# Two layers of attention beside experts on eight cores: one clamp moved from VectorE to GpSimd, and the loops in a new order

## The chip, the cores and the metric

The kernel runs on all 8 cores of one Trainium2 chip. The metric is the device time in microseconds of the slowest core. Each core takes one half of the rows of one of the four sequences, with no traffic between cores; keys and values of the whole sequence are made on both cores of a pair.

## The reference, cut to what matters

Two layers. In each, attention and a mixture of experts read the same normalised x, and the experts' output gates the attention's. Layer 0's experts clamp both halves of their inner product:

```python
xn = layernorm(x)
gu = einsum('th,ehn->ten', xn, gate_up_proj) + gate_up_bias   # 8 experts, I = 256
gate = minimum(gu[..., :I], 7.0)
up = clip(gu[..., I:], -7.0, 7.0)
act = (up + 1.0) * gate * sigmoid(1.702 * gate)
down = einsum('tei,eih->teh', act, down_proj) + down_bias     # top 2, weighted
x = x + attention0(xn) * silu(moe0)      # 16 heads of 8, block-causal, 4 x 512 tokens
xn = layernorm(x)
x = x + attention1(xn) * silu(moe1)      # 16 heads of 64, relative bias; 15 experts, top 3, and a shared one
```

## The kernel before, in words

Every engine has its program written out by hand, in order; semaphores tie them together. Products that need float32's precision are made of three float16 passes (`three_passes`, L114 to L117): high by high, low by high, high by low. The high part is a ScalarE copy, the low part a subtraction on VectorE or GpSimd.

Front of layer 0: VectorE takes the statistics of x (L144, L147), GpSimd raises the variance to -0.5 (L168), VectorE normalises (L154), TensorE transposes (L173), ScalarE keeps the high half (L187) and VectorE the low half (L159). The first projection weights are split on the way, high on ScalarE (L324), low on VectorE (L329, L331), ahead of the normalisation. TensorE runs matmuls on zeros (`keep_busy`, L124) in its waits: 20 and then 8 before the transposes.

Layer 0's main loop goes over four quads of four heads. A quad has six rounds of raw scores for the maxima (`tensor_maxima`, L450 to L459; `vector_maxima`, L473 and L477; a last tile's maximum is joined by `vector_lone`, L488), one step that turns the maxima into rows (`tensor_rows`, L498, L500; ScalarE keeps them, L506), six rounds of transposed scores (L518) and exps (L531), and three weighted sums (L547), then copied (L557), turned (L562) and normalised (L568, L570). Maxima run one quad ahead.

Beside each quad go four units of the experts, two an expert: TensorE makes the gate half and the up half (`tensor_part`), VectorE adds the bias and limits the gate (L639), ScalarE takes the tanh (L655) and the scaled up half (L648), VectorE clamps the up half in place (L660) and joins tanh and gate (`vector_glu`, L665), GpSimd multiplies both (`gpsimd_hidden`, L673; the last unit is VectorE's, L681), TensorE makes the down product (L700), VectorE accumulates (L714). The gate and up halves have one bank of PSUM each, so a gate half waits for the gate before to be read, an up half for the up before. The clamp is this:

```python
def vector_clamp(dve, u):
    dve.wait_ge(s["up_done"], u + 1)
    nc.vector.tensor_scalar(up[:, u % 3, :], up[:, u % 3, :], (LIMIT + 1) / 2,
                            (1 - LIMIT) / 2, ALU.min, ALU.max).then_inc(s["up_ready"], 1)
```

GpSimd also splits the expert weights (L613) and layer 1's projection weights (`gpsimd_late`, L1885), ScalarE giving the high parts (L609, L1876). Both free slots of three-slot rings, which the SP queue refills in one order: w_gu and w_late loads alternate.

At the end of layer 0 come the last weighted sum, its turn, the last down product, the projection (L794, L800) and the update.

Layer 1 goes over eight pairs of heads: keys and queries (high and low), maxima (L1216, L1219, L1230), a row of them (L1238, L1246), transposed scores (L1258 to L1273) in two ticks, exp (L1282), its high part on ScalarE (L1288) and low part on GpSimd (L1295), weighted sums (L1319 to L1323), and two experts (L1394, L1408). The order of its ticks is a loop of conditions on t.

Of the kernel before, what the change touches and what calls it, by code (L numbers as in the profile page):

```python
# [25 lines left out]
NT = S // P  # L26
NO = OWN // P
H = 16
D0, D1 = C // H, 64
G = 4  # L30
NG0 = H // G
# [11 lines left out]
BUSY = (20, 4, 9, 13, 2, 11)  # L43
# [539 lines left out]
def experts0(nc, m, xh, xl, w, gu_split, cw, acc, bank, route, maxima_taken,  # L583
# [121 lines left out]
    def vector_accumulate(dve, e):  # L705
# [7 lines left out]
        for t in range(NT):  # L713
# [6 lines left out]
            "scalar_tanh": scalar_tanh, "vector_clamp": vector_clamp, "vector_glu": vector_glu,  # L720
# [32 lines left out]
def layer0(nc, m, k, x, w, loaded, later, const_parts):  # L753
# [3 lines left out]
    with ExitStack() as ctx:  # L757
# [51 lines left out]
        def _(pe):  # L809
# [4 lines left out]
            keep_busy(nc, k["idle"], bank[:, 0, :], 8)  # L814
# [60 lines left out]
            for quad in range(0, NG0 + 1):  # L875
                maxima(quad + 1, 0)
                weighted(quad - 1, 2)
# [3 lines left out]
                turned(quad - 1)  # L881
                transposed(quad, 1)
                maxima(quad + 1, 1)
                route_turn(quad)
                part(quad, 1, 0)
                part(quad, 1, 1)
                maxima(quad + 1, 2)
                transposed(quad, 2)
                down(quad - 1, 1)
                part(quad, 2, 0)  # L890
                maxima(quad + 1, 3)
                route_bias(quad)
                transposed(quad, 3)
                weighted(quad, 0)
                part(quad, 2, 1)
                transposed(quad, 4)
                maxima(quad + 1, 4)
                weighted(quad, 1)
                part(quad, 3, 0)
# [3 lines left out]
                down(quad, 0)  # L903
                rows(quad + 1)
# [7 lines left out]
        def _(dve):  # L912
# [4 lines left out]
            proj["vector_weights"](dve)  # L917
# [3 lines left out]
            norm["vector_norm"](dve)  # L921
            norm["vector_low"](dve)
# [29 lines left out]
            def clamp(q, n):  # L952
                if 0 <= q < NG0:
                    moe["vector_clamp"](dve, 4 * q + n)

# [12 lines left out]
            for quad in range(0, NG0 + 1):  # L968
                glu(quad - 1, 3)
                clamp(quad - 1, 3)  # L970
                accumulate(quad - 1, 0)
                maxima(quad + 1, 0)
                gate(quad, 0)
                normalise(quad - 1)
                maxima(quad + 1, 1)
                clamp(quad, 0)
                gate(quad, 1)
                maxima(quad + 1, 2)
                glu(quad, 0)
                lone(quad + 1, 2)  # L980
                accumulate(quad - 1, 1)
                maxima(quad + 1, 3)
                gate(quad, 2)
                route_acc(quad)
                clamp(quad, 1)
                glu(quad, 1)
                maxima(quad + 1, 4)
                gate(quad, 3)
                glu(quad, 2)
                maxima(quad + 1, 5)  # L990
                lone(quad + 1, 5)
                clamp(quad, 2)
# [10 lines left out]
        def _(act):  # L1003
# [52 lines left out]
            for quad in range(0, NG0 + 1):  # L1056
                tanh(quad - 1, 3)
                exp(quad - 1, 5)
                rows(quad)
                kept(quad - 1)  # L1060
                late(quad - 1, 3)
                exp(quad, 0)
                up(quad, 0)
                exp(quad, 1)
                split(quad - 1, 1)
                route_turn(quad)
                late(quad, 0)
                up(quad, 1)
                tanh(quad, 0)
                exp(quad, 2)  # L1070
                split(quad, 0)
                late(quad, 1)
                tanh(quad, 1)
                exp(quad, 3)
                tanh(quad, 2)
                late(quad, 2)
                up(quad, 2)
                exp(quad, 4)
                up(quad, 3)
# [5 lines left out]
        def _(pool):  # L1085
# [21 lines left out]
            for t in range(ROUNDS):  # L1107
                if split_at(t) is not None:
                    moe["gpsimd_split"](pool, split_at(t))
            def hidden(q, n):  # L1110
# [11 lines left out]
            for quad in range(-1, NG0):  # L1122
                hidden(quad, 1)
                late(quad, 0)
                late(quad, 1)
                late(quad, 2)
                split(quad, 0)
# [292 lines left out]
def layer1(nc, m, k, x, w, loaded, han, e1_dram, proj_dram, out_dram):  # L1420
# [5 lines left out]
    with ExitStack() as ctx:  # L1426
# [39 lines left out]
        TICKS = H  # L1466

# [6 lines left out]

        def turn_at(t):

            return (t - 3) // 2 if t % 2 == 1 and t >= 3 else None

        def value_at(t):

            return NT + (t - 3) // 2 if t in (3, 5, 7, 9) else None
# [50 lines left out]
        def _(pe):  # L1532
# [18 lines left out]
            for t in range(TICKS + 1):  # L1551
                p, u = divmod(t, 2)
                if t == 0:
                    att["tensor_transposed"](pe, t)
                if u == 0 and 1 <= p < NK:
                    if p == 1:
                        pe.wait_ge(g["v_done"], 3)
                    if turn_at(t - 1) is not None:
                        pe.wait_ge(g["zts_ready"], turn_at(t - 1) + 1)
                    att["tensor_row"](pe, p)  # L1560
                if t + 2 < TICKS:
                    att["tensor_maxima"](pe, t + 2)
                if u == 0 and p + 2 < NK:
                    if p == 1:
                        pe.wait_ge(route["acc_ready"], 1)
                    if value_at(t - 1) is not None:
                        pe.wait_ge(g["v_done"], value_at(t - 1) + 1)
                    att["tensor_keys"](pe, p + 2)
                if u == 1 and p + 2 < NK:
                    if p == 0:  # L1570
                        pe.wait_ge(g["v_done"], 3)
                    att["tensor_queries"](pe, p + 2)
                if value_at(t) is not None:
                    pe.wait_ge(att["k_done"], min(p + 3, NK))
                    tensor_values(pe, value_at(t))
                if t == TICKS - 2:
                    tensor_out(pe, 0, 3)
                if 0 < t < TICKS:
                    att["tensor_transposed"](pe, t)
                if t == TICKS - 1:  # L1580
                    tensor_out(pe, 3, NK - 3)
                if u == 0:
                    if t == 0:
                        pe.wait_ge(att["row_kept"], 1)
                        tensor_values(pe, 2)
                        pe.wait_ge(g["v_done"], 2)
                        tensor_values(pe, 3)
                    if p >= 1:
                        moe["tensor_down"](pe, p - 1)
                else:  # L1590
                    if t == 1:
                        pe.wait_ge(att["k_done"], 3)
                        route["tensor_turn"](pe)
                    if turn_at(t) is not None:
                        tensor_turn(pe, turn_at(t))
                    moe["tensor_up"](pe, p)
                    if t == 1:
                        route["tensor_bias"](pe)
                if t >= 1:
                    att["tensor_weighted"](pe, t - 1)  # L1600
# [11 lines left out]
        def _(dve):  # L1612
# [20 lines left out]
            for t in range(TICKS + 1):  # L1633
# [368 lines left out]
```

## Time and profile before

| | |
|---|---|
| time, median of 3 runs | 205.26 us (205.15 to 205.26) |
| the profiled execution's own time | 205.22 us |
| its span, slowest core (core 7) | 203.4 us |
| spans of the eight cores | 200.4 to 203.4 us |
| TensorE busy | 187.0 us, 92% |
| VectorE busy | 147.1 us, 72% |
| ScalarE busy | 119.3 us, 59% |
| GpSimd busy | 92.1 us, 45% |

A profile shows one execution on the slowest core. Its times are from the first instruction of that core; the time of the run is some 2 us longer. PE is TensorE (PEld its weight loads), DVE VectorE, ACT ScalarE, POOL GpSimd, SP the queue of loads. A busy TensorE is not TensorE at its peak: it overlaps matmuls, and their ends are modelled. The busy share of the whole span is a mean over stages: layer 0's loop runs from 33 to 101 us, layer 1's from 124 to 195, and each has its own limit.

### The profile page before, as it was taken

Reading aid. Unit: us, or ns where it says so; the run is one execution under the profiler, and the core shown is the slowest. Engines: PE = TensorE matmul, PEld = TensorE weight load, DVE = VectorE, ACT = ScalarE, POOL = GpSimd, SP = SyncE. Lnnn points to the kernel's source line nnn. Section 1 sums busy time; section 2 is a strip of 40 time slices with the busy share of each in tenths; the row PEclk is TensorE's granted clock in tenths of the full one; section 3 lists DMA queues with packets and bytes.
Section 4 is the critical chain, followed back from the end, with each engine's and each line's share of the span. In section 5 each row is a group of like instructions: output and inputs, shape, how many; then the busy total and the mean of one; then the engine's idle time right before and its main releaser. Section 6 shows DMA issues by size and latency. Waiting matters only on the chain. (4 is left out here: it accounts for less than half of the span.)

```text
span 203.4 us, 4557 instructions; the slowest of 8 cores (200.4 to 203.4 us)
## 1 busy us (share of the span) xinstructions
PE 187.0 (92%) x1775; PEld 109.5 (54%) x1775; DVE 147.1 (72%) x315; ACT 119.3 (59%) x201; POOL 92.1 (45%) x107
## 2 busy tenths in 40 slices
PE   7999999998899889899878889799999999999992
PEld 2444233336355452654664443477676677768881
DVE  0745788999999999986858479867668585663342
ACT  2234333975878586599520156575968778586550
POOL 8490211058527723965610401454547373565730
PEclk9997999999999999999999999999999999999998
DMA  4982998103110300200000680000000000000000
GB/s 150 174 325 50 155 266 204 58 3 100 31 55 21 90 23 0 58 23 2 19 3 0 174 342 3 0 0 5 0 3 3 2 3 0 3 0 3 3 0 26
DMA packets 11348, 12.11 MB, mean 60 GB/s; under 512 B 632, under 2 KB 9128, under 8 KB 11200
## 3 DMA queue, kind: packets, MB, share of 16 engines
q1 hardware_dynamic: 11184, 11.55, 21.0%
q8 instruction: 14, 0.23, 0.5%
q10 hardware_dynamic: 144, 0.28, 0.4%
q14 instruction: 6, 0.05, 0.1%
HBM read 11.66 MB, written 0.17 MB: 58 GB/s over the span
## 5 line engine op out<-in xcount | busy, mean ns | idle before, releaser
L1295 POOL TENSOR_TENSOR a_pl<-a_p,a_ph 128x1024 f16<-128x1024 f32 (+1 forms) x16 | 33.6, 2099 | 34.5 <-ACT a_ph L1288 34.5
L673 POOL TENSOR_TENSOR e_hid<-e_th,e_up 128x512 f32<-128x512 f32 x15 | 20.6, 1373 | 27.6 <-DVE e_th L665 17.6
L124 PE MATMUL bank<-idle 128*128 128x512 f16 x88 | 25.7, 427 | 2.2 <-POOL idle L1086 1.3
L1282 ACT ACTIVATE a_p<-bank 128x1024 f32<-128x1024 f32 x16 | 16.4, 1024 | 14.6 <-PE bank L1273 11.0
L531 ACT ACTIVATE a_pt<-bank 128x1024 f32<-128x1024 f32 (+2 forms) x24 | 21.1, 879 | 1.9 <-PE bank L518 1.7
L1230 DVE TENSOR_REDUCE a_mx<-bank 128x2 f16<-128x1024 f32 x16 | 19.6, 1226 | 1.0 <-PE bank L1219 0.3
L477 DVE TENSOR_REDUCE a_top<-bank 128x2 f16<-128x384 f32 (+2 forms) x24 | 19.0, 819 | 0.8 <-PE bank L450 0.5
L613 POOL TENSOR_TENSOR w_gul<-w_gu,w_guh 128x512 f16<-128x512 f32 x8 | 9.2, 1154 | 17.6 <-ACT w_guh L609 17.6
L700 PE MATMUL bank<-w_down,e_hid 128*128 128x128 f32 x128 | 16.4, 281 | 0.8 <-issue 0.8
L1288 ACT ACTIVATE a_ph<-a_p 128x1024 f16<-128x1024 f32 x16 | 16.9, 1056 | 0.3
L124 PEld LDWEIGHTS bank<-idle 128*128 128x128 f16 x88 | 9.2, 107 | 14.4 <-issue 6.6
L700 PEld LDWEIGHTS bank<-w_down,e_hid 128*128 128x128 f32 x128 | 14.9, 191 | 2.2 <-issue 1.9
L1408 DVE SCALAR_TENSOR_TENSOR acc<-bank,cw,acc 128x128 f32<-128x128 f32 x32 | 9.8, 347 | 8.2 <-PE bank L1394 7.9
L1319 PE MATMUL bank<-v_parts,a_pl 128*128 128x65 f16 x128 | 13.4, 193 | 0.0
L1321 PE MATMUL bank<-v_parts,a_ph 128*128 128x64 f16 x128 | 13.4, 195 | 0.0
L648 ACT ACTIVATE e_up<-bank,e_upb 128x512 f32<-128x512 f32 x16 | 10.9, 683 | 4.2 <-PE bank L117 4.2
L1323 PE MATMUL bank<-v_parts,a_ph 128*128 128x65 f16 x128 | 13.4, 192 | 0.0
L639 DVE TENSOR_SCALAR e_gate<-bank,more 128x512 f32<-128x512 f32 x16 | 11.8, 739 | 2.0 <-PE bank L117 2.0
L114 PE MATMUL bank<-xh,w_guh 128*128 128x512 f16 x32 | 12.3, 385 | 0.9 <-DVE e_gate L639 0.5
L665 DVE SCALAR_TENSOR_TENSOR e_th<-e_th,e_gate 128x512 f32<-128x512 f32 x16 | 11.8, 738 | 1.4 <-ACT e_th L655 1.4
L1246 DVE CAST a_negs<-bank 128x256 f16<-128x256 f32 x8 | 3.4, 424 | 13.0 <-PE bank L1238 13.0
L117 PE MATMUL bank<-xl,w_guh 128*128 128x512 f16 x32 | 12.2, 380 | 0.0
(204 smaller groups left out, 481.7 us busy)
## 6 DMA issues: line engine op xcount, KB each, us to landing
han<-rb_scratch SPq DMA_DIRECT2D x3, 1024.0 KB, 13.0
w_gu<-in_gu SPq DMA_DIRECT2D x8, 256.0 KB, 7.3
w_e<-in_e SPq DMA_DIRECT2D x4, 512.0 KB, 8.0
w_late<-in_late SPq DMA_DIRECT2D x16, 96.0 KB, 2.0
w_down<-in_down SPq DMA_DIRECT2D x1, 1024.0 KB, 10.8
more<-in_more SPq DMA_DIRECT2D x1, 553.0 KB, 6.0
w_proj<-in_proj SPq DMA_DIRECT2D x1, 512.0 KB, 8.9
first<-in_first ACTq DMA_DIRECT2D x1, 269.5 KB, 4.5
```

Source lines behind the costliest of these rows:

```text
L124: nc.tensor.matmul(out, idle[:, 0:P], idle[:], start=True, stop=True)
L477: ins = nc.vector.reduce_max(top[:, g % 2, i, 64 * pair:64 * pair + 64:32], smax[:, :, at:at + SEEN[i]], AXX)
L531: nc.scalar.activation(pt[:, c % 3, 2 * pair:2 * pair + 2, 0:w], st[:, :, 0:w], ACT.Exp, scale=scale).then_inc(s["exp_done"], 1)
L673: nc.gpsimd.tensor_tensor(hid[:, u % 4, :], th[:, u % 3, :], up[:, u % 3, :], ALU.mult).then_inc(s["hid_done"], 1)
L700: ins = nc.tensor.matmul(out[:, i * C:(i + 1) * C], hid[:, (2 * e + half) % 4, i * P:(i + 1) * P], w["down"][:, e, half, :], start=half == ...
L1230: nc.vector.reduce_max(mx[:, p % 2, i, 0:P:D1], smax[:], AXX).then_inc(s["max_taken"], 1)
L1282: nc.scalar.activation(p32[:, t % 2], st[:], ACT.Exp).then_inc(s["exp_done"], 1)
L1288: nc.scalar.activation(ph[:, t % 2], p32[:, t % 2], ACT.Copy).then_inc(s["hi_ready"], 1)
L1295: nc.gpsimd.tensor_tensor(pl[:, t % 2, some], p32[:, t % 2, some], ph[:, t % 2, some], ALU.subtract).then_inc(s["lo_ready"], 1)
L1319: nc.tensor.matmul(ob, pl[:, t % 2, j, cols], v1[:, ch, 2 * p + j, 0:DV], start=(ch, j, i) == (0, 0, 0), stop=False)
L1321: nc.tensor.matmul(ob[:, 0:D1], ph[:, t % 2, j, cols], v1[:, ch, 2 * p + j, DV:], start=False, stop=False)
L1323: ins = nc.tensor.matmul(ob, ph[:, t % 2, j, cols], v1[:, ch, 2 * p + j, 0:DV], start=False, stop=(ch, j, i) == (NT - 1, 1, NO - 1))
```

## The change

The clamp goes to GpSimd, at its own places in GpSimd's order. Layer 0's loops on all four engines, and layer 1's, are written in a new order; the idle matmuls before the first transposes go from 20 and 8 to 14 and 5; VectorE splits the first weights behind the normalisation, not ahead of it. Nothing else that is computed changes. In layer 1, pairs run from the second tick of one pair to the first of the next, and the maxima of a pair's first tick are made half a pair earlier.

```diff
-BUSY = (20, 4, 9, 13, 2, 11)
+BUSY = (14, 4, 9, 13, 2, 11)
...
-    def vector_clamp(dve, u):
-        dve.wait_ge(s["up_done"], u + 1)
-        nc.vector.tensor_scalar(up[:, u % 3, :], up[:, u % 3, :], (LIMIT + 1) / 2,
+    def gpsimd_clamp(pool, u):
+        pool.wait_ge(s["up_done"], u + 1)
+        nc.gpsimd.tensor_scalar(up[:, u % 3, :], up[:, u % 3, :], (LIMIT + 1) / 2,
...
-            keep_busy(nc, k["idle"], bank[:, 0, :], 8)
+            keep_busy(nc, k["idle"], bank[:, 0, :], 5)
...
-            proj["vector_weights"](dve)
...
             norm["vector_norm"](dve)
+            proj["vector_weights"](dve)
             norm["vector_low"](dve)
```

TensorE's quad in layer 0, after (before, `rows(quad + 1)` and `down(quad, 0)` closed the loop, `maxima(quad + 1, 0)` opened it, `turned` stood behind the first parts and `part(quad, 2, 1)` and `part(quad, 3, 0)` each stood one weighted sum later):

```python
for quad in range(-1, NG0 + 1):
    down(quad - 1, 0); rows(quad); weighted(quad - 1, 2); route_turn(quad + 1)
    maxima(quad + 1, 0); transposed(quad, 0); part(quad, 0, 0); part(quad, 0, 1)
    transposed(quad, 1); maxima(quad + 1, 1); turned(quad - 1)
    part(quad, 1, 0); part(quad, 1, 1); maxima(quad + 1, 2); route_bias(quad)
    transposed(quad, 2); down(quad - 1, 1); part(quad, 2, 0); part(quad, 2, 1)
    transposed(quad, 3); maxima(quad + 1, 3); weighted(quad, 0); part(quad, 3, 0)
    maxima(quad + 1, 4); transposed(quad, 4); weighted(quad, 1); part(quad, 3, 1)
    maxima(quad + 1, 5); transposed(quad, 5)
```

The diff of GpSimd's loop in layer 0, whole:

```diff
-            for quad in range(-1, NG0):
+            for quad in range(0, NG0 + 1):
+                clamp(quad - 1, 3)
+                hidden(quad - 1, 3)
+                split(quad - 1, 1)
+                clamp(quad, 0)
+                clamp(quad, 1)
+                late(quad - 1, 2)
+                split(quad, 0)
+                hidden(quad, 0)
+                late(quad - 1, 3)
+                clamp(quad, 2)
                 hidden(quad, 1)
                 late(quad, 0)
+                hidden(quad, 2)
                 late(quad, 1)
-                late(quad, 2)
-                split(quad, 0)
-                hidden(quad, 2)
-                late(quad, 3)
-                hidden(quad, 3)
-                split(quad, 1)
-                hidden(quad + 1, 0)
```

VectorE's quad in layer 0, after; its gates, glu steps and accumulations are now one index behind the maxima:

```python
for quad in range(0, NG0 + 2):
    normalise(quad - 2); gate(quad - 1, 1); maxima(quad, 2); glu(quad - 1, 0)
    route_acc(quad - 1); accumulate(quad - 2, 1); gate(quad - 1, 2); maxima(quad, 3)
    glu(quad - 1, 1); lone(quad, 2); maxima(quad, 4); gate(quad - 1, 3)
    maxima(quad, 5); lone(quad, 5); glu(quad - 1, 2); glu(quad - 1, 3)
    accumulate(quad - 1, 0); maxima(quad + 1, 0); gate(quad, 0); maxima(quad + 1, 1)
```

TensorE's pair in layer 1, after (before: row, maxima, keys, transposed, down, weighted, then maxima, queries, values, transposed, turn, up, weighted); ScalarE's new order there has `turned` ahead of the second `high_p`:

```python
for pair in range(-1, NK + 1):
    queries(pair + 2); maxima(pair + 1, 1); made_values(pair); weighted(pair - 1, 1)
    transposed(pair, 1); route_turn(pair); out(pair - 1, 3, NK - 3); up(pair)
    turn(pair - 1); route_bias(pair); maxima(pair + 2, 0); weighted(pair, 0)
    row(pair + 1); keys(pair + 3); out(pair + 1, 0, 3); first_values(pair + 1)
    transposed(pair + 1, 0); down(pair)
```

## Rows read from the trace of the kernel before

**Rows 1.** Spans and granted clock of the cores.
```profile
core 3: 201.7 us, clock 0.999
...
core 7: 203.4 us, clock 0.988
```

**Rows 2.** TensorE by stretch, core 7 and then core 4: us, busy (instructions), granted clock, DMA share, GB/s.
```profile
17.00:19.00 2.00, 2.00 (x9) 0.62 0.04 8
...
102.00:104.00 2.00, 2.00 (x11) 0.50 0.00 0
```

**Rows 3.** Busy time by stretch, core 7: stretch, PE, PEld, DVE, ACT, POOL, clock, DMA.
```profile
33.20:48.70 15.50, 14.19 (x111) 6.84 (x111) 14.44 (x23) 11.81 (x20) 5.63 (x6) 1.00 0.24 76
48.70:66.90 18.20, 16.79 (x143) 8.70 (x143) 18.13 (x34) 12.84 (x22) 10.21 (x10) 1.00 0.17 52
...
85.10:100.90 15.80, 15.76 (x149) 8.88 (x149) 12.53 (x25) 12.29 (x21) 10.19 (x10) 1.00 0.07 19
...
123.70:133.70 10.00, 8.57 (x93) 5.21 (x94) 8.49 (x20) 6.65 (x11) 2.69 (x3) 1.00 0.01 2
...
142.80:186.30 43.50, 43.48 (x588) 31.13 (x585) 28.47 (x56) 32.09 (x52) 24.45 (x15) 1.00 0.01 2
```

**Rows 4.** VectorE: the clamps' group from 48.7 to 66.9, then its timeline.
```profile
L660 DVE TENSOR_SCALAR e_up<-e_up 128x512 f32<-128x512 f32 x5 | 3.4, 686 | 0.0
...
66.00 0.89 DVE L488 TENSOR_TENSOR a_top<-a_tile,a_lone 128x2 f16<-128x2 f32 x1
66.81 0.41 DVE L660 TENSOR_SCALAR e_up<-e_up 128x512 f32<-128x512 f32 x1
...
67.74 1.49 DVE L660 TENSOR_SCALAR e_up<-e_up 128x512 f32<-128x512 f32 x1
```

**Rows 5.** GpSimd's timeline of the same time: start us, us, instruction.
```profile
65.71 1.15 POOL L613 TENSOR_TENSOR w_gul<-w_gu,w_guh 128x512 f16<-128x512 f32 x1
67.30 1.65 POOL L673 TENSOR_TENSOR e_hid<-e_th,e_up 128x512 f32<-128x512 f32 x1 [0.43 <-DVE e_up L660]
```

**Rows 6.** GpSimd's groups by form: count, busy us, mean ns, idle before.
```profile
L673 POOL TENSOR_TENSOR e_hid<-e_th,e_up 128x512 f32<-128x512 f32 x15 | 20.6, 1373 | 27.6 <-DVE e_th L665 17.6 <-DVE e_up L660 9.0 <-PE bank L700 1.0
...
L1755 POOL CAST r_parts<-r_tab 16x384 f16<-16x384 f32 x1 | 0.5, 497 | 0.0
...
L617 POOL TENSOR_SCALAR e_upb<-more 128x16 f32<-128x16 f32 x1 | 0.2, 203 | 0.0
```

**Rows 7.** The timeline at the end of layer 0, VectorE and then TensorE.
```profile
99.82 1.50 DVE L660 TENSOR_SCALAR e_up<-e_up 128x512 f32<-128x512 f32 x1
...
100.05 0.90 PE L547 MATMUL bank<-a_pt,v 128*32 128x257 f32 x24
101.70 0.66 PE L562 MATMUL bank<-first,a_ot 128*128 128x128 f32 x4 [0.75 <-ACT a_ot L557]
103.17 2.02 PE L700 MATMUL bank<-w_down,e_hid 128*128 128x128 f32 x16 [0.81 <-issue]
```

**Rows 8.** The timeline of the front, and the same power in layer 1.
```profile
6.53 0.95 DVE L329 TENSOR_TENSOR p_wl<-first,p_wh 128x768 f16<-128x768 f32 x1
6.71 1.65 POOL L168 TENSOR_TENSOR n_rstd<-n_var,n_power 128x4 f32<-128x4 f32 x1 [1.35 <-DVE n_var L149]
...
8.40 1.12 DVE L154 TENSOR_SCALAR n_xn<-x,n_mv,n_rstd 128x128 f32<-128x128 f32 x4 [0.65 <-POOL n_rstd L168]
...
10.07 0.58 PEld L173 LDWEIGHTS bank<-first,n_xn 128*128 128x128 f32 x4
...
12.31 0.10 PEld L117 LDWEIGHTS bank<-xl,p_wh 128*128 128x128 f16 x1 [0.20 <-DVE xl L159]
...
111.92 1.02 POOL L168 TENSOR_TENSOR n_rstd<-n_var,n_power 128x4 f32<-128x4 f32 x1 [1.57 <-DVE n_var L149]
```

**Rows 9.** TensorE's row matmuls of layer 1's second and third pair.
```profile
133.70 0.27 PE L1238 MATMUL bank<-moved,a_mx 128*128 128x128 f16 x2
...
142.78 0.27 PE L1238 MATMUL bank<-moved,a_mx 128*128 128x128 f16 x2
```

More of the change, by code:

```diff
@@ L873, in route_bias @@
                     route["tensor_bias"](pe)
-            for quad in range(0, NG0 + 1):
+            for quad in range(-1, NG0 + 1):
+                down(quad - 1, 0)
+                rows(quad)
+                weighted(quad - 1, 2)
+                route_turn(quad + 1)
                 maxima(quad + 1, 0)
-                weighted(quad - 1, 2)
                 transposed(quad, 0)
@@ L887, in _ @@
                 maxima(quad + 1, 2)
+                route_bias(quad)
                 transposed(quad, 2)
@@ L966, in accumulate @@
                     moe["vector_accumulate"](dve, 2 * q + n)
-            for quad in range(0, NG0 + 1):
+            for quad in range(0, NG0 + 2):
+                normalise(quad - 2)
+                gate(quad - 1, 1)
+                maxima(quad, 2)
+                glu(quad - 1, 0)
+                route_acc(quad - 1)
+                accumulate(quad - 2, 1)
+                gate(quad - 1, 2)
+                maxima(quad, 3)
+                glu(quad - 1, 1)
+                lone(quad, 2)
+                maxima(quad, 4)
+                gate(quad - 1, 3)
+                maxima(quad, 5)
+                lone(quad, 5)
+                glu(quad - 1, 2)
                 glu(quad - 1, 3)
-                clamp(quad - 1, 3)
                 accumulate(quad - 1, 0)
@@ new lines, in weighted, with out @@
+            def weighted(p, u):
+                if 0 <= p < NK and 2 * p + u < H - 1:
+                    att["tensor_weighted"](pe, 2 * p + u)
+            def out(p, first, last):
+                if p == NK - 1:
+                    tensor_out(pe, first, last)
+            for pair in range(-1, NK + 1):
+                queries(pair + 2)
+                maxima(pair + 1, 1)
+                made_values(pair)
+                weighted(pair - 1, 1)
+                transposed(pair, 1)
+                route_turn(pair)
+                out(pair - 1, 3, NK - 3)
+                up(pair)
+                turn(pair - 1)
+                route_bias(pair)
+                maxima(pair + 2, 0)
+                weighted(pair, 0)
+                row(pair + 1)
+                keys(pair + 3)
+                out(pair + 1, 0, 3)
+                first_values(pair + 1)
+                transposed(pair + 1, 0)
+                down(pair)
@@ new lines, in _ @@
+            for pair in range(-1, 7):
+                row(pair + 1)
+                maxima(pair + 2, 0)
+                second_value(pair + 1)
+                route_top(pair + 1)
+                keys(pair + 3)
+                accumulate(pair)
+                maxima(pair + 2, 1)
+                third_value(pair + 1)
+                queries(pair + 3)
+                normalise(pair)
+                route_acc(pair + 1)
+                made_values(pair + 1)
+            att["vector_low"](dve)
@@ new lines, in _ @@
+            for pair in range(-2, NK + 1):
+                high_p(pair - 1, 0)
+                route_turn(pair - 1)
+                first_value(pair + 2, 2)
+                queries(pair + 1)
+                made_values(pair - 1)
+                exp(pair - 1, 1)
+                turned(pair - 2)
+                high_p(pair - 1, 1)
+                relu(pair - 1)
+                split(pair)
+                keys(pair + 2)
+                first_value(pair, 3)
+                exp(pair, 0)
@@ L1729, in _, with low, split @@
             moe["gpsimd_split"](pool, 0)
-            for t in range(TICKS):
-                att["gpsimd_low"](pool, t)
-                if t % 2 == 1 and t // 2 + 1 < NK:
-                    moe["gpsimd_split"](pool, t // 2 + 1)
+            def low(p, u):
+                if 0 <= p < NK:
+                    att["gpsimd_low"](pool, 2 * p + u)
+            def split(p):
+                if 1 <= p < NK:
+                    moe["gpsimd_split"](pool, p)
+            for pair in range(-1, 7):
+                low(pair + 1, 0)
+                low(pair + 1, 1)
+                split(pair + 2)
 def relative_tables(nc, m, rb, rb_scratch):
```

283 lines of the change are left out of this document (132 added, 151 removed).

## The prediction, made before the change was run

> **What bounds the kernel now.** I read the cores first. The profiled run took 205.22 us; its slowest core spans 203.4 us, so 1.8 us lie outside the span. Core 7 is slowest because its TensorE clock was granted at about half speed between 17 and 21 us; core 3, without that, ends at 201.7 [rows 1, 2]. All terms below are for core 7 and are taken off 205.22, which is 0.04 under the median of the three runs, 205.26. A measurement of this kernel can tell about 0.2% (0.4 us) from no change.
>
> Then the busy time by stretch [rows 3]. In a middle quad of layer 0 (48.7 to 66.9 us, and the next, which repeats it) VectorE is busy 18.13 of 18.20 us, TensorE 16.79, GpSimd 10.21: VectorE sets the pace. In quad 0 (33.2 to 48.7) TensorE is busy 14.19 of 15.5, in the last quad 15.76 of 15.8: that one is TensorE's already. In layer 1's steady stretch (142.8 to 186.3) TensorE is busy 43.48 of 43.5. There a new order can gain nothing.
>
> Last, the instructions of VectorE and GpSimd around 67 us [rows 4, 5]. An undisturbed clamp takes 0.41 us (66.81). The clamp at 67.74 takes 1.49: it ends only when GpSimd's hidden product (67.30 to 68.95) is done. The tiny maximum at 66.00 takes 0.89 and ends as GpSimd's split (65.71 to 66.86) does. So the two engines block each other, and the clamp costs more than its work.
>
> **The parts and their prices.**
>
> Clamp off VectorE. A middle quad has four, and the clamps in that stretch average 0.69 [rows 4]: 2.7 us. The 18.13 of VectorE become 15.4, under TensorE's 16.8. So TensorE is next, and a middle quad can't fall under 16.8. I laid the new order out by hand for one such quad with durations from these rows: TensorE's steps add up to 16.4 with handoffs; VectorE's fit between them; every wait that I followed (gate before the next gate half, taken maxima before the next maxima, exps before the next transposed scores, GpSimd's products before each down) is met 0.3 us or more ahead. I take 16.8: 1.4 a quad, two quads, 2.8. Bounds: 0 (the order waits as long elsewhere) and 3.6 (16.4).
>
> Quad 0: its idle TensorE time is 1.3 [rows 3]. The router's transposes now fill the wait for the first kept rows. I take 0.9, bounds 0 and 1.3. The last quad: 0.1.
>
> Clamp onto GpSimd. No row shows this operation at this size. Lower bound: a one-input cast of 384 elements takes 0.50 and a two-operator tensor_scalar of 16 elements 0.20, so some 0.8 ns an element and 0.6 us for 512. Upper bound: the two-input product of 512 elements, 1.37 [rows 6]. It is nearest the cast in inputs and the tensor_scalar in form; I take 0.6. Four make GpSimd 12.6 of 16.8 us, with the upper bound 15.7. Either way it is covered by TensorE, if it isn't late. What queues behind a waiting clamp are the hidden products, the weight splits and the late splits; what waits for these are the downs, the next expert's gate half and the SP queue's loads of w_late and w_gu. In my layout the products for the first down of a quad are ready 1.1 us early, the split over 3. With 1.37 that 1.1 shrinks to a few tenths. The late splits move about half a quad back; the SP queue's load of the last gate weights, behind them in its queue, still lands about a quad early.
>
> GpSimd prices can also be weighed by a page. The Trainium skill, GPSIMD Engine Reference, section Elementwise, side-by-side cycle accounting, gives some 2.6 cycles an element for two-input work and about one for bodies of up to two operations; by the one an estimate is 0.65 us, by the other 1.3, and the sum stays the same with either.
>
> End of layer 0. After the last weighted sum (100.05, ends 100.9) TensorE turns it at 101.70, but the last down starts at 103.17: VectorE comes late to the last unit's product, through the blocked clamp at 99.82 [rows 7]. Without it the last down follows the turn at 102.3: 0.85. The last clamp on GpSimd has 1.5 us of room. Bounds 0 and 0.9.
>
> Front. The rstd power on GpSimd takes 1.65 us beside VectorE's split of the first weights (6.53 to 7.48), but 1.02 in layer 1 where nothing runs beside it [rows 8]. With the split behind the normalisation it is 0.63 earlier. The nine idle matmuls removed held the transposes until 10.07 though xn was ready at 9.52. Now, worked out with these durations: rstd 7.73, xn 8.9, weights split until 10.1 (0.95 and a smaller one) in the time in which VectorE waits for the high half, low half until 10.8; the first product with the low half goes from 12.31 to about 10.85. I take 1.5. On other cores I find 0.5 to 1.7 (those that wait longest for x gain least), so bounds 0.5 and 1.7. The price of the new place is that the weights are now later than the high half by 0.4: it is in the sum.
>
> Layer 1. The steady pair keeps its matmuls and its 9.08 us (133.70 to 142.78) [rows 9]: 0, bounds -0.3 and +0.3 for all of it. Up to the second pair's row matmul at 133.70 TensorE is busy only 8.57 of 10.0 us [rows 3, 9]. The new order puts maxima, keys and values ahead of the first transposed scores. Followed, the second pair's transposed scores start at 133.5 in place of 135.1. I take 1.3, bounds 0 and 1.7. At the end ScalarE now copies the turned piece ahead of the last high half: 0.3 lost, bounds 0 and 0.4.
>
> Sum: 1.5 + 0.9 + 2.8 + 0.1 + 0.85 + 1.3 - 0.3 = 7.15, so 205.22 - 7.15 = 198.1 us.
>
> **Rivals.**
>
> Port. GpSimd holds what VectorE needs for more of the time: 12.6 us of a shorter quad against 10.2. Four glu steps and two maxima a quad read two SBUF tiles, as the blocked one of 66.00 did (0.89 us for two elements). If each meets a GpSimd instruction three times in four and waits half of 1.2 us, that is 2.7 a quad; VectorE's other work is 15.4, less the 0.7 that the row of 66.00 waits today 14.7, so it is back at 17.4. Against it: TensorE's order gives VectorE 2 us of slack, and blocked time is partly its waiting time. A middle quad gains 0.8 in place of 1.4, quad 0 0.5: the sum falls by 1.6 to 5.55, and the time is 199.7. The Trainium skill warns of just this in Perfetto Trace Analysis, section Optimizing Scalar/DVE Operations: VectorE and GpSimd share an SBUF read port, so that moving work between the two might not help. The row of 67.74 agrees that they exclude each other.
>
> Order. The layer 0 loops stay at 18.2 because another wait of the new order takes the place, at the one-bank gate and up tiles above all. Only front, end and layer 1 gain: 205.22 - 3.35 = 201.9. The 100% busy VectorE speaks against it.
>
> Slower. A GpSimd clamp is dearer than any elementwise row: the power costs 1.02 us for 4 elements, so GpSimd has slow operations. GpSimd's quad is 10.2 plus four clamps; from 2.0 us a clamp it passes today's 18.2, and from about 2.3 it eats the other gains too. At 3.0 us a quad is 22.2, 4 longer, over three and a half quads 14, less 3.35: 216. The cast and tensor_scalar rows speak against it, as min and max are as simple.
>
> Clock. A half-speed stretch costs its core 1.5 to 2 us: core 7 at 17 to 21, core 4 at 102 to 104 [rows 2]. TensorE had run many tiny or few matmuls before each. With nine idle matmuls fewer one core may get two of them, +1.8: 199.9; with a shorter gap at the end of layer 0 the slowest may lose one: 196.3. Both are ends of the forecast's own case.
>
> **Chances.** Forecast 0.62, port 0.18, order 0.11, slower 0.05; 0.03 for a layer 1 order that gives back 0.6 us a pair (eight pairs, 198.1 + 4.8 = 202.9); 0.01 for gains and losses that cancel. The range for 8 in 10 takes the forecast's case from 196.0 (the upper bounds of quads and layer 1) over the port case and up to 201.0, just short of the order case, so that 0.2 is left out above. Faster by over 0.2% are the first three and the fifth, 0.94; within 0.2%: 0.01; slower: 0.05.
>
> **What would show it.** Right: no clamp on VectorE; GpSimd tensor_scalar of 128x512 about 0.6 us each; the first row matmuls of quads 1, 2 and 3 about 16.8 us apart in place of 18.2; VectorE with idle time that TensorE ends; layer 0's first power 1.02; last down within 1.5 us of the last weighted sum; pairs of layer 1 still 9.1 apart, the second starting about 1.5 earlier relative to the first maxima. Wrong: quads 18 us apart, glu steps of over 1 us in most places, GpSimd clamps over 2 us, or longer pairs in layer 1.

## The result, and the profile after

The kernel after takes 194.97 us, median, where the one before takes 205.22: a ratio of 0.951, 95% interval 0.948 to 0.954. The forecast was 198.1, with a range from 196.0 to 201.0; the gain is some 3 us larger than forecast and 1.0 us outside the range. The profiled execution took 195.06 us, its slowest core spans 193.3. Executions over 1.5% above the fastest of the same kernel count as slow (one of the four of the kernel after, 197.61), and the ratios leave them out.

The cores of the kernel after, to be set beside [rows 1]:

```profile
core 0: 191.7 us, clock 0.999
core 1: 193.3 us, clock 0.996
core 2: 193.1 us, clock 0.990
...
core 7: 191.5 us, clock 0.996
```

Core 1 is the slowest, because x lands late there: its first statistics of x start at 6.15 us, on core 7 at 4.35. Core 2 has a half-speed stretch in the front (clock 0.54 from 15 to 18 us).

The busy time by stretch of the kernel after, core 1, as in [rows 3] (stretch, PE, PEld, DVE, ACT, POOL, clock, DMA): quad 0, the two middle quads, the last quad, and layer 1 from its second row matmul to its last.

```profile
31.30:45.40 14.10, 14.10 (x111) 6.91 (x112) 12.95 (x20) 11.93 (x20) 6.42 (x7) 1.00 0.55 128
45.40:61.20 15.80, 15.80 (x145) 8.62 (x144) 15.59 (x30) 12.58 (x23) 12.57 (x14) 1.00 0.21 60
61.20:77.00 15.80, 15.80 (x146) 8.61 (x144) 15.56 (x30) 12.61 (x23) 12.59 (x14) 1.00 0.16 43
77.00:93.60 16.60, 15.85 (x152) 8.84 (x149) 10.90 (x25) 12.38 (x23) 14.88 (x16) 1.00 0.09 25
...
124.00:176.00 52.00, 51.48 (x698) 36.96 (x696) 33.87 (x68) 37.55 (x63) 29.34 (x18) 1.00 0.01 2
```

A middle quad went from 18.20 to 15.8 us, and TensorE has no gap left in it. The point that matters is in the count: it runs the same matmuls as in [rows 3] (143 there, 145 and 146 here: the cut of the stretch), yet its busy time fell from 16.79 to 15.80.

The timeline of TensorE shows how that can be (kernel after, core 1: start us, us, instruction):

```profile
61.21 0.38 PE L498 MATMUL bank<-q,moved 128*128 128x512 f16 x1
...
65.38 0.38 PE L114 MATMUL bank<-xh,w_guh 128*128 128x512 f16 x1
65.59 0.38 PE L115 MATMUL bank<-xh,w_gul 128*128 128x512 f16 x1
65.81 0.38 PE L117 MATMUL bank<-xl,w_guh 128*128 128x512 f16 x1
66.03 0.38 PE L114 MATMUL bank<-xh,w_guh 128*128 128x512 f16 x1
...
76.99 0.38 PE L498 MATMUL bank<-q,moved 128*128 128x512 f16 x1
```

A matmul of 512 columns is on record for 0.38 us, but the next one starts 0.22 after it. In an unbroken run only the 0.22 count. The last one ahead of a wait counts with its whole 0.38, so a wait behind such a matmul turns 0.16 us of waiting into busy time, and a shorter one is not seen at all. Where the matmul that waits could have run beside the one ahead of it, more is hidden. The same matmuls of the old order, in the kernel before (core 7) and in the one with the clamp alone (core 1, its run is below), show it:

```profile
52.61 0.39 PE L518 MATMUL bank<-a_qm,k 32*128 32x512 f16 x2
53.33 0.36 PE L450 MATMUL bank<-k,q 32*128 32x448 f16 x2 [0.33 <-DVE a_top L477]
...
54.07 0.38 PE L114 MATMUL bank<-xh,w_guh 128*128 128x512 f16 x1 [0.24 <-DVE e_gate L639]
```
```profile
65.89 0.39 PE L518 MATMUL bank<-a_qm,k 32*128 32x512 f16 x2
65.90 0.36 PE L450 MATMUL bank<-k,q 32*128 32x448 f16 x2
...
66.28 0.38 PE L114 MATMUL bank<-xh,w_guh 128*128 128x512 f16 x1
```

From the first to the last of these it is 1.46 us before and 0.39 where nothing waits: 1.07 of waiting, of which the profile shows 0.33 + 0.24 as idle.

VectorE and GpSimd in a middle quad (groups by form, 45.4 to 61.2: count, busy us, mean ns):

```profile
L665 DVE SCALAR_TENSOR_TENSOR e_th<-e_th,e_gate 128x512 f32<-128x512 f32 x5 | 4.1, 832 | 0.0
...
L488 DVE TENSOR_TENSOR a_top<-a_tile,a_lone 128x2 f16<-128x2 f32 x2 | 0.3, 161 | 0.0
```
```profile
L673 POOL TENSOR_TENSOR e_hid<-e_th,e_up 128x512 f32<-128x512 f32 x4 | 5.4, 1353 | 2.6 <-DVE e_th L665 1.9 <-POOL e_up L660 0.7
...
L660 POOL TENSOR_SCALAR e_up<-e_up 128x512 f32<-128x512 f32 x4 | 2.4, 612 | 0.4 <-ACT e_up L648 0.2
```

The clamp costs GpSimd 0.61 us (0.6 was taken). VectorE's tiny maximum, 0.89 us in [rows 4], takes 0.16.

The end of layer 0, to be set beside [rows 7]:

```profile
92.20 0.61 POOL L660 TENSOR_SCALAR e_up<-e_up 128x512 f32<-128x512 f32 x1
...
93.09 0.68 DVE L681 TENSOR_TENSOR e_hid<-e_th,e_up 128x512 f32<-128x512 f32 x1
...
93.58 0.66 PE L562 MATMUL bank<-first,a_ot 128*128 128x128 f32 x4 [0.75 <-ACT a_ot L557]
...
94.08 1.95 PE L700 MATMUL bank<-w_down,e_hid 128*128 128x128 f32 x16
...
95.86 0.60 PE L794 MATMUL bank<-first,z 128*128 128x128 f32 x4
```

The last down product follows the turn at once. From the turn to the projection's turn it is 2.28 us; it was 3.33 before.

The front, beside [rows 8]:

```profile
7.79 1.03 POOL L168 TENSOR_TENSOR n_rstd<-n_var,n_power 128x4 f32<-128x4 f32 x1 [2.44 <-DVE n_var L149]
8.86 1.11 DVE L154 TENSOR_SCALAR n_xn<-x,n_mv,n_rstd 128x128 f32<-128x128 f32 x4 [0.96 <-POOL n_rstd L168]
9.26 1.10 PE L173 MATMUL bank<-first,n_xn 128*128 128x128 f32 x4 [0.23 <-DVE n_xn L154]
9.89 0.95 DVE L329 TENSOR_TENSOR p_wl<-first,p_wh 128x768 f16<-128x768 f32 x1
...
11.91 0.38 PE L117 MATMUL bank<-xl,p_wh 128*128 128x512 f16 x1
```

The power takes 1.03, and the transposes wait for xn, no longer for idle matmuls.

Where the time came from, by the starts of the row matmuls and turns, core 7 before against core 1 after. Each line is one stretch of the span:

| stretch | before | after | gain | forecast |
|---|---|---|---|---|
| start to quad 0's row matmul | 33.23 | 31.28 | 1.95 | 1.5 |
| quad 0 | 15.52 | 14.15 | 1.37 | 0.9 |
| two middle quads, each | 18.20 | 15.78 | 4.84 for two | 2.8 |
| last quad, to its turn | 16.56 | 16.59 | -0.03 | 0.1 |
| turn to projection's turn | 3.33 | 2.28 | 1.05 | 0.85 |
| layer 1, first to last row matmul | 63.37 | 62.26 | 1.11 | 1.3 |
| last row matmul to the end | 17.13 | 17.25 | -0.12 | -0.3 |

From the projection's turn to layer 1's first row matmul both take 17.90. The gains add up to 10.2 us; the spans, 203.4 and 193.3, differ by 10.1 (the rest is rounding). The middle quads alone make two thirds of the miss.

### The profile page after: what moved, and what is told of

The parts are those of the page before. It is cut to its first block and busy times, and to the rows that moved or that the text cites. A ratio compares the mean times of both kernels' runs of the same rounds, so it can differ in the third digit from the quotient of the medians.

```text
span 193.3 us, 4539 instructions; the slowest of 8 cores (191.5 to 193.3 us)
## 1 busy us (share of the span) xinstructions
PE 180.5 (93%) x1766; PEld 107.6 (56%) x1766; DVE 136.1 (70%) x299; ACT 117.9 (61%) x201; POOL 102.9 (53%) x123
## 5 line engine op out<-in xcount | busy, mean ns | idle before, releaser
L124 PE MATMUL bank<-idle 128*128 128x512 f16 x79 | 21.7, 399 | 4.1 <-DVE n_var L149 2.0
L673 POOL TENSOR_TENSOR e_hid<-e_th,e_up 128x512 f32<-128x512 f32 x15 | 20.1, 1337 | 8.0 <-issue 3.8
L613 POOL TENSOR_TENSOR w_gul<-w_gu,w_guh 128x512 f16<-128x512 f32 x8 | 10.6, 1322 | 10.4 <-ACT w_guh L609 10.4
L124 PEld LDWEIGHTS bank<-idle 128*128 128x128 f16 x79 | 7.9, 103 | 14.0 <-issue 6.3
L665 DVE SCALAR_TENSOR_TENSOR e_th<-e_th,e_gate 128x512 f32<-128x512 f32 x16 | 13.1, 832 | 2.6 <-ACT e_th L655 2.6
L660 POOL TENSOR_SCALAR e_up<-e_up 128x512 f32<-128x512 f32 x16 | 10.1, 630 | 8.9 <-ACT e_up L648 7.9
L1246 DVE CAST a_negs<-bank 128x256 f16<-128x256 f32 x8 | 3.4, 425 | 15.8 <-PE bank L1238 15.8
L1319 PEld LDWEIGHTS bank<-v_parts,a_pl 128*128 128x128 f16 x128 | 11.9, 96 | 0.8 <-POOL a_pl L1295 0.2
```

Of the source, the lines that this page charges most:

```text
L124: nc.tensor.matmul(out, idle[:, 0:P], idle[:], start=True, stop=True)
L673: nc.gpsimd.tensor_tensor(hid[:, u % 4, :], th[:, u % 3, :], up[:, u % 3, :], ALU.mult).then_inc(s["hid_done"], 1)
L1319: nc.tensor.matmul(ob, pl[:, t % 2, j, cols], v1[:, ch, 2 * p + j, 0:DV], start=(ch, j, i) == (0, 0, 0), stop=False)
```

## The experiments

In each, the stretches of the table above were read on all eight cores. Quad times agree to 0.02 us between cores unless said, so the traces tell the parts apart more finely than the times of whole runs. The kernel before was timed beside each, at 205.1 us.

**The clamp alone.** The old orders, with each clamp on GpSimd right ahead of its hidden product.

```diff
+                clamp(quad, 1)
                 hidden(quad, 1)
...
+                clamp(quad, 2)
                 hidden(quad, 2)
                 late(quad, 3)
+                clamp(quad, 3)
                 hidden(quad, 3)
                 split(quad, 1)
+                clamp(quad + 1, 0)
                 hidden(quad + 1, 0)
```

> The kernel before, with the clamp of the up half moved to GpSimd, each right ahead of its hidden product; every other order stays, front and layer 1 too. Theory A (the engine of the clamp carries layer 0's gain): VectorE's middle quad falls from 18.1 busy to 15.5, TensorE becomes the pace, middle quads 15.8 to 16.4 apart, time about 198.5 to 200.5. Theory B (the order carries it): with the clamp in series ahead of each hidden product GpSimd's chain gets longer and TensorE's old order waits for it and for the old gates; middle quads 17 or more apart, time 202 or more. Theory C (GpSimd and VectorE block each other by as much as was moved): quads 17.5 to 18.2, time 204 to 205.

Measured: 202.83 us, ratio 0.990 (0.987 to 0.993). The middle quads are 16.45 apart on every core, just past theory A's slower end (16.4): 1.75 us of the 2.42. The whole time is not theory A's: its quads come with a time that lies in theory B's range. Quad 0 gained only 0.24. A middle quad of this kernel, core 1 (columns as above):

```profile
62.03:78.48 16.45, 16.12 (x144) 8.54 (x144) 15.83 (x30) 12.72 (x22) 12.72 (x14) 1.00 0.15 43
```

TensorE's order and matmuls are those of before, and it is busy 16.12, not 16.79. So the forecast's floor of 16.8 was never one. One wait is left in the quad, ahead of its row matmul: 0.33 us as the profile shows it, 0.50 by the starts (2.39 from the start of the last down product, 1.89 in the kernel after). It is for the tiny maximum, which ends with GpSimd's split:

```profile
61.08 0.89 DVE L488 TENSOR_TENSOR a_top<-a_tile,a_lone 128x2 f16<-128x2 f32 x1
```
```profile
60.79 1.16 POOL L613 TENSOR_TENSOR w_gul<-w_gu,w_guh 128x512 f16<-128x512 f32 x1
```

The end of layer 0 got longer, 4.20 from turn to turn in place of 3.33:

```profile
94.88 0.35 ACT L1876 ACTIVATE late_h<-w_late 128x192 f16<-128x192 f32 x1
...
95.31 0.55 POOL L1885 TENSOR_TENSOR late_l<-w_late,late_h 128x192 f16<-128x192 f32 x1 [0.31 <-ACT late_h L1876]
95.94 0.61 POOL L660 TENSOR_SCALAR e_up<-e_up 128x512 f32<-128x512 f32 x1
96.59 0.69 DVE L681 TENSOR_TENSOR e_hid<-e_th,e_up 128x512 f32<-128x512 f32 x1 [1.97 <-POOL e_up L660]
```

The clamp stands behind a late split which waits for ScalarE; VectorE waits 1.97 us for the clamp. On three of eight cores (2, 6 and 7) TensorE's clock then fell to about 0.5 for some 3 us between 97 and 103 us, and the same stretch took 5.6 to 5.7.

**The order alone.** The kernel after, with the clamp back on VectorE ahead of each glu step.

```diff
+                clamp(quad - 1, 0)
                 glu(quad - 1, 0)
...
+                clamp(quad - 1, 1)
                 glu(quad - 1, 1)
```

and so for the other two; GpSimd's four clamps go.

> The kernel after, with the clamp back on VectorE, right ahead of each glu step; new order, front and layer 1 stay. Theory A: layer 0 goes back to VectorE's bound: middle quads 17.6 to 18.2 apart, and only front (1.1), end of layer 0 (0.5) and layer 1 (1.1) are gained: about 202 to 203. Theory B: the order carries it: middle quads 16.5 or less, time 199 or less.

Measured: 198.34 us, ratio 0.970 (0.966 to 0.974). The middle quads are 17.23 and 17.17, a gain of 1.0 each with VectorE doing all it did before, and 0.4 us under theory A's low end; the time lies under theory A and inside theory B's. Quad 0 is 14.38, the end 2.67. Groups of VectorE in a middle quad, core 0:

```profile
L665 DVE SCALAR_TENSOR_TENSOR e_th<-e_th,e_gate 128x512 f32<-128x512 f32 x5 | 4.5, 900 | 0.0
...
L660 DVE TENSOR_SCALAR e_up<-e_up 128x512 f32<-128x512 f32 x4 | 1.7, 418 | 0.0
...
L488 DVE TENSOR_TENSOR a_top<-a_tile,a_lone 128x2 f16<-128x2 f32 x2 | 0.3, 164 | 0.0
```

The same 34 instructions take 17.1 us in place of 18.13. A clamp takes 0.42 (0.69 before), the tiny maximum 0.16 (0.52 in the same group of before), a glu step 0.90 (0.72 before): 4 x 0.27 + 2 x 0.35 - 4 x 0.18 = 1.1 less. About 1 us of VectorE's full quad was not work but standing blocked beside GpSimd.

**The front alone.** The three edits of the front on the kernel before.

```diff
-BUSY = (20, 4, 9, 13, 2, 11)
+BUSY = (14, 4, 9, 13, 2, 11)
...
-            keep_busy(nc, k["idle"], bank[:, 0, :], 8)
+            keep_busy(nc, k["idle"], bank[:, 0, :], 5)
...
-            proj["vector_weights"](dve)
...
             norm["vector_norm"](dve)
+            proj["vector_weights"](dve)
```

> The kernel before with the front's three edits alone (14 and 5 idle matmuls, the first weights' low half behind the normalisation). The prediction's term: 1.5 us, bounds 0.5 to 1.7, so 203.7. From the traces of before and after, set against the landing of x on each core: 1.1 us on cores whose clock was whole, so 204.1; a rival is that a core then gets a stretch of half clock between 15 and 21 us, as core 7 of before: then 0 to 0.3 gained.

Measured: 203.8 us, ratio 0.995 (0.992 to 0.998). From the first statistics of x to quad 0's row matmul all eight cores take 25.13 us. In the kernel before they take 25.76 to 27.0, and core 7 with its half-speed stretch 28.16.

**Layer 1's order alone**, on the kernel before, on TensorE, VectorE, ScalarE and GpSimd:

```diff
-            for t in range(TICKS + 1):
...
+            for pair in range(-1, NK + 1):
+                queries(pair + 2)
+                maxima(pair + 1, 1)
```

> The kernel before with layer 1's new order alone, on TensorE, VectorE, ScalarE and GpSimd. The prediction's terms: 1.3 gained at the start, 0.3 lost at the end, 1.0 in all, 204.2; the steady pair stays 9.08. Rival: the new order only helps because layer 0's new end hands over another state (late weights split earlier or later); alone it gains under 0.4: 204.9 or more.

Measured: 204.14 us, ratio 0.995 (0.992 to 0.997). First to last row matmul 62.26, the tail some 0.13 longer, on all cores: exactly the kernel after's layer 1, so the rival is out. The second pair comes 0.73 earlier (10.77 to 10.04), and the last two pairs give 0.15 and 0.20.

**The last clamp ahead of the late split**, on the kernel with the clamp alone:

```diff
-                late(quad, 3)
                 clamp(quad, 3)
+                late(quad, 3)
```

> The kernel with the clamp alone on GpSimd, and one step more: the last clamp of a quad ahead of the late split that stood ahead of it. Theory: the end of layer 0 lost 0.87 us there (4.20 us from the turn to the projection's turn, 3.33 before) because the last clamp queued behind a late split that waits for ScalarE. Then the gap falls to 3.3 or less, most likely near 2.7, and quads stay 16.45 apart. Rival: the gap comes from VectorE's accumulation ahead of its last product; then it stays 4.2.

Measured: 201.42 us, ratio 0.983 (0.979 to 0.988). From turn to turn 3.34 on all cores, quads 16.45. The wait in GpSimd's queue was the whole of the 0.87; the guess of 2.7 was too low, as the clamp and VectorE's product are still behind the turn. No core has a half-speed stretch at this place, but that may be chance: of the 40 cores of the kernel before and of the four runs that keep its 3.33 here, 5 have one.

**The weight split behind the third hidden product**, on top of that:

```diff
-                split(quad, 0)
                 clamp(quad, 2)
                 hidden(quad, 2)
+                split(quad, 0)
```

> As the run with the last clamp ahead, and in addition GpSimd's first weight split of a quad goes behind the third hidden product. Theory: what keeps this order at 16.45 and not 15.8 a quad is the tiny maximum ahead of the row matmul, which takes 0.89 us because it ends only when that split (60.79 to 61.95) ends, and the row matmul starts at 62.03: with a short clamp of 0.6 us in that place it ends by 61.5, and a quad takes 15.9 to 16.1. Rival 1: something else is next at once: 16.3 or more. Rival 2: the split is now late for the next expert's gate half: 16.6 or more.

Measured: 202.92 us, ratio 0.989 (0.984 to 0.995); middle quads 16.85, and the last one 17.71 in place of 16.56; quad 0 gained, 14.86 for 15.28. Rival 2 holds: TensorE waits for the split.

```profile
L114 PE MATMUL bank<-xh,w_guh 128*128 128x512 f16 x8 | 3.1, 385 | 0.8 <-POOL w_gul L613 0.8
```

The wait ahead of the row matmul did go, as the timelines of VectorE and GpSimd show:

```profile
62.66 0.47 DVE L488 TENSOR_TENSOR a_top<-a_tile,a_lone 128x2 f16<-128x2 f32 x1
```
```profile
62.49 0.61 POOL L660 TENSOR_SCALAR e_up<-e_up 128x512 f32<-128x512 f32 x1
```

The tiny maximum now ends with the clamp (at 63.1), so it still stands blocked, for 0.3 and not 0.7 us. Less the 0.8 and the 0.16 that a wait hides, 15.9 would be left; that is worked out, not run.

**Half of each down product**, on the kernel after; the output lacks the other half of layer 0's inner product.

```diff
-            for half in range(2):
+            for half in range(1):
```

> The kernel after, with the down products of layer 0 made from one half of the inner product only, so that TensorE has 32 matmuls of 128 columns in two downs where it had 32 in a quad halved to 16: about 1.9 us less a quad; the output leaves out that half. Theory T (TensorE alone bounds the quad of 15.78; VectorE's 15.6 busy contains about 1 us in which it waits blocked by GpSimd or has room): middle quads 14.4 to 15.1 apart. Theory V (VectorE is at its limit beside it): 15.5 to 15.7.

Measured: 193.47 us, ratio 0.947 (0.940 to 0.953), beside 0.951 of the whole kernel after; middle quads 15.38.

```profile
59.19:74.56 15.37, 14.29 (x127) 6.82 (x128) 15.30 (x30) 12.69 (x23) 12.93 (x14) 1.00 0.16 43
```

TensorE got 1.5 us less busy time (15.80 to 14.29), and the quad fell by 0.40 only: theory V, or a little under its low end. VectorE, busy 15.30 of 15.37, is 0.4 us behind TensorE in the kernel after. Relieving TensorE alone gains no more than that; relieving VectorE alone was not run.

**Each clamp twice**, on the kernel after, the first into a tile of its own:

```diff
+        nc.gpsimd.tensor_scalar(twin[:, u % 3, :], up[:, u % 3, :], (LIMIT + 1) / 2,
+                                (1 - LIMIT) / 2, ALU.min, ALU.max)
         nc.gpsimd.tensor_scalar(up[:, u % 3, :], up[:, u % 3, :], (LIMIT + 1) / 2,
                                 (1 - LIMIT) / 2, ALU.min, ALU.max).then_inc(s["up_ready"], 1)
```

> The kernel after, with GpSimd making each clamp a second time into a tile of its own: four more instructions of 0.61 us a quad, so that GpSimd is busy 15.0 of 15.8. Theory 1 (GpSimd has room and VectorE takes no harm): middle quads 15.8 to 16.0, the end of layer 0 0.6 longer (one more clamp on the path). Theory 2 (the port: VectorE's glu steps wait for GpSimd's instructions): VectorE's glu mean grows from 0.83 to over 0.95 and quads to 16.3 or more. Theory 3 (GpSimd becomes late for the downs and splits): quads 16.5 or more with TensorE waiting for GpSimd by name.

Measured: 203.8 us, ratio 0.994 (0.991 to 0.997): nearly all of the gain is gone. On core 3, whose clock was whole, the middle quads are 17.40 and 16.98. Theory 3 holds: the down product waits for GpSimd by name.

```profile
78.43 2.05 PE L703 MATMUL bank<-w_down,e_hid 128*128 128x128 f32 x16 [1.13 <-POOL e_hid L676]
```

2.45 us more of GpSimd work a quad cost 1.2 to 1.6 us, so the order holds about 1 us of room for GpSimd. VectorE's glu steps took 0.91 on average in the first of these two quads and 0.70 in the second, against 0.87 in both of the kernel after: theory 2's 0.95 is not reached, and four steps that are 0.04 longer do not make 1.6 us. Core 3 ends at 198.9 us, and at 192.8 in the kernel after; the slowest ends at 202.2, and the difference goes with the clock. Five cores have a half-speed stretch between 60 and 67 us, three have none. Core 1, middle quad, second half of it:

```profile
57.00:66.60 9.60, 8.13 (x60) 4.85 (x61) 7.73 (x11) 5.76 (x10) 8.54 (x11) 0.82 0.20 58
```

That quad took 19.02 there and 17.40 on core 3.

**The idle matmuls alone**, on the kernel before:

```diff
-BUSY = (20, 4, 9, 13, 2, 11)
+BUSY = (14, 4, 9, 13, 2, 11)
...
-            keep_busy(nc, k["idle"], bank[:, 0, :], 8)
+            keep_busy(nc, k["idle"], bank[:, 0, :], 5)
```

> The kernel before with the idle matmuls of the front cut from 20 and 8 to 14 and 5 and nothing else. Measured from the first statistics of x to quad 0's row matmul, on cores with a whole clock: before 25.8 to 27.0 us, spread by when x lands (the earliest landing has the longest stretch); with all three edits 25.13 on every core. Theory: the idle matmuls held the transposes only where x lands early, so this edit takes away the spread and leaves about 25.75 on every core. Rival: it is worth nothing while GpSimd's power ends late; then the spread stays.

Measured: 204.47 us, ratio 0.999 (0.996 to 1.003), no difference. From x's statistics to quad 0's row matmul: 25.75 or 25.76 on six cores; core 6 has 25.47, where GpSimd's power took 1.03 and not 1.65, and core 3, where a half-speed stretch lies from 15 to 18 us, 27.13. The theory holds.

**The weights' split alone**, on the kernel before:

```diff
-            proj["vector_weights"](dve)
...
             norm["vector_norm"](dve)
+            proj["vector_weights"](dve)
```

> The kernel before with only VectorE's split of the first weights moved behind the normalisation. Theory: GpSimd's power takes 1.03 us in place of 1.65, which is worth 0.63 us, but only where the idle matmuls do not hold the transposes: cores where x lands late (5 us or more) fall to 25.13 from the statistics to quad 0's row matmul, cores where it lands at 4.0 to 4.3 keep 26 or more. Rival: it gains 0.6 on every core alike.

Measured: 205.17 us, ratio 1.002 (1.000 to 1.004), no difference. The same stretch, with the start of x's statistics in brackets: 25.13 (6.16), 25.35 (5.06), 25.40 (5.08), 26.40 (5.16), 26.11 (4.12), 26.91 (4.09), 27.10 (4.13), and 28.82 (4.32), which has a half-speed stretch. The mechanism holds, but x's landing is not all that sorts the cores: of the four with x after 5 us only one reaches 25.13. On core 1 (26.40) xn starts 2.70 after the statistics, as on all, but the idle matmuls end at 10.20 us, 5.0 after the statistics, and the transposes start with their end (the last 20 of 28, and the transposes):

```profile
4.70 5.50 PE L124 MATMUL bank<-idle 128*128 128x512 f16 x20
10.04 0.60 PE L173 MATMUL bank<-first,n_xn 128*128 128x128 f32 x4
```

The idle matmuls start at 1.32 us on every core, at first 0.43 us apart and then 0.22 (the granted clock reads 1.00 in the part shown, so it does not tell why). On core 1 the first 12 have the longer step, on cores 2 and 6 (25.35 and 25.40) the first 7. So the time at which the step halves sorts the cores as much as x does. The power and the idle matmuls are two waits for the same transposes, and the later one sets the start. Only the two edits together give 25.13 on all cores.

## Why the prediction was too cautious

**The step that failed is the middle quad's floor**: "a middle quad can't fall under 16.8". It took TensorE's busy time in [rows 3] as work. The kernel with the clamp alone has TensorE's instructions and order of before, and quads of 16.45, of which 0.50 is still a wait: the old order without any wait takes 15.95 by the starts. So before, TensorE waited 18.20 - 15.95 = 2.25 us a quad, where its busy share shows 1.41. That hides 0.84 of the 1.0 between 16.79 and 15.78 in "busy". The other 0.17 comes with the new order, which among other things puts maxima and transposed scores next to each other: once a quad (62.57 to 63.11 us in the kernel after) they take 0.54 together and took 0.32 each, apart. The layout by hand, 16.4 with handoffs, was too long as well; which of its handoffs is not known. Even the far bound of 3.6 was too small: it was 4.84. This one term explains 2.0 of the 3.0 us, and it pushed the low end of the range above the result.

**VectorE set the pace, but not by work alone.** That the quad was VectorE's held: with the clamp alone its busy time falls from 18.13 to 15.83, and the quad by 1.75. But I gave the new order no price of its own, only the task of reaching the floor. The order alone gives 1.0 a quad, by setting blocked instructions free, and 0.67 where the clamp is gone already: the 0.50 of waiting for the blocked tiny maximum, and the 0.17. The two overlap: 1.75 and 1.0 apart, 2.42 together. And the clamp alone would not have brought the forecast: it ends at 202.83.

**Quad 0** gave 1.37, forecast 0.9, over the upper bound of 1.3, which was again idle time read from a busy share. It is almost all order: 1.14 by order, 0.24 by the clamp.

**GpSimd's clamp** cost 0.61 (0.6 taken), and nothing on the path. But its room was smaller than I wrote: with the upper price of 1.37 it would have been busy 15.6 of 15.8, and the run with each clamp twice shows that 0.6 more a clamp already costs 1.2 to 1.6 a quad. So "Either way it is covered by TensorE, if it isn't late" is true of 0.61 and not of the upper price, where it would have been late. The two estimates that I drew from the Trainium skill, GPSIMD Engine Reference, section Elementwise — side-by-side cycle accounting, don't come out of its cycles: at its 1.03 and 2.6 cycles an element and the 1.2 GHz of its example, an estimate for 512 elements is 0.44 and 1.11 us, not 0.65 and 1.3. Measured are 0.61 for the clamp and 1.35 for the product.

**End of layer 0**: 1.05 for 0.85, over the bound of 0.9, the mechanism as said; 0.66 of it comes with the order while the clamp is still VectorE's. On GpSimd the clamp's place decides: behind a late split it cost 0.87.

**Front**: the two steps (power beside the split, idle matmuls) are both real. On cores with a whole clock they give 0.6 to 1.9. Core 7's 1.95 in the table is a mixture. Relative to x, its first product with the low half starts 7.38 us after the statistics before and 5.76 after: 1.6, the forecast's 1.5. From there to quad 0's row matmul it is 20.78 before and 19.37 on cores without a half-speed stretch there, before and after: 1.4 is the half-speed stretch that is not there after. Less 1.1 for x's later landing on the core that is now slowest. That the two last nearly cancel is luck.

**Layer 1** gave 0.99 net in the traces for 1.0, and that is luck too: 0.35 of it comes at the last two pairs, where I had put nothing, the second pair gave 0.73 for 1.3, and the end lost 0.12 for 0.3. The steady pair stayed at 9.08.

**The rivals.** Port: the blocking is real (the 1.1 us freed by order, the tiny maximum that ends with GpSimd's clamp). With this the trace agrees with the Trainium skill, Perfetto Trace Analysis, section Optimizing Scalar/DVE Operations, which says that VectorE and GpSimd share an SBUF read port. Blocking did not hold the quads back here, since a glu step that waits 0.15 is still in time. Order: out, quads are 15.78. Slower: out by price. Clock: it put the gain at the end of layer 0, where cores 1 and 4 had a half-speed stretch before (4.8 us from turn to turn) and none has after. What the slowest core lost was the one in the front, worth 1.4, beside a late x.

## What to carry to other kernels

A busy engine's share is no floor: take the distance from start to start in an unbroken run, or the same instructions in a stretch without waits, and count each wait as some 0.16 us longer than it shows (0.14 to 0.37 here). When an engine reads 100% busy, first look for instructions whose time varies (0.41 and 1.49 us for one form, [rows 4]): that part is blocked time, and an order can free it without moving any work. Where two waits end at the same instruction, taking away one is worth little while the other is left (ratios 0.999 and 1.002 apart, 0.995 together), and an operation moved to another engine's queue pays for whatever waits ahead of it there.

## What the runs showed of the hardware

GpSimd's one-input clamp, too, held up a two-input operation of VectorE: the tiny maximum at 62.66 took 0.47 us and ended with the clamp of 62.49 to 63.10.

A cast of 128x8 took GpSimd 0.99 us at 10.10 in the kernel after, while VectorE ran its split of the weights (9.89 to 10.84); beside nothing it took 0.19 before.

Half-speed stretches follow places where TensorE waits, but not on every core that waits: with 4.20 us from turn to turn three of eight cores had one, with 3.34 none of sixteen, in the kernel before (3.33) two of eight, and in the kernel after (2.28) none. In the front none to three cores in eight have one, and it costs its core from 1.4 us (26.55 against 25.13, core 2 after) to about 3. In the kernel after every core also has a low clock in its last 2 to 4 us, which costs next to nothing: its tail is 17.25 us on most cores, as in the kernel with layer 1's order alone, which has none there. The slowest core sets the time, so stretches in the loops can take part of a gain away. The clamp alone gives 0.24 + 3.5 - 0.87 = 2.9 us by its stretches. In three executions, whose lowest core clock was 0.986 to 0.988, it took 202.2 to 202.4 us, 2.7 to 2.9 less than the 205.1 beside it; in two, in which it was 0.969, 203.3 and 203.5, 1.6 and 1.8 less.
